# Eight-core macaron block: order of the first FFN tiles and weight splits, unit size at the end of the scan, and the place of the inverse deviation in the second FFN

## The diff under test

In the first FFN all three gate tiles of the first piece get their high by high products first; before, the first tile was finished before the next was begun. The router's scores are turned after all three tiles. ACT takes `h_high` ahead of the SiLU table load and the high halves of pieces 2 to 4 earlier in its list; DVE takes the low half of piece 3 ahead of the first product, and those of pieces 4 and 5 one place earlier. The first small constants are loaded once x has landed. In the scan the last two batches go by units, on DVE and POOL, and DVE multiplies both units of the last batch by r. In the second FFN h is x minus its mean, without the inverse deviation; this enters as the scale of SiLU and of the router's tanh, and in the product with U.

```diff
             pool.wait_ge(r_out, 1)
-            for b in range(BATCHES):
+            for b in range(SPLIT_AT + 1):                     # SPLIT_AT = BATCHES - 2
...
+                if b < SPLIT_AT:
+                    nc.gpsimd.tensor_tensor(by_unit(rs(b)), by_unit(state[:, b % 2]), all_units(r_t[:]),
+                                            ALU.mult).then_inc(rs_done, 1)
+                else:
+                    for u in range(UB):
+                        pool.wait_ge(scan_done, SPLIT_AT + u + 1)
+                        nc.gpsimd.tensor_tensor(by_unit(rs(b))[:, u], by_unit(state[:, b % 2])[:, u], r_t[:],
+                                                ALU.mult).then_inc(rs_done, 1)
...
+            act.wait_ge(x_loaded[OWN], 16)
             act.dma_start(cst[:, 0:C_ROUTE_END], c_d[:, 0:C_ROUTE_END]).then_inc(route_c_loaded, 16)
...
             norm_root(N_F1)
+            h_high(False)
             load_table(0, ACT.Silu)
-            h_high(False)
             piece_high(1)
+            piece_high(2)
             route(False)
-            piece_high(2)
+            piece_high(3)
             silu(0)
+            sigmoid(False)
             silu(1)
-            piece_high(3)
-            sigmoid(False)
             it_high(0)
+            piece_high(4)
             it_high(1)
-            piece_high(4)
...
             piece_low(2)
+            piece_low(3)
             product(0)
-            route(False, lambda: piece_low(3), lambda: None, lambda: product(1))
+            route(False, lambda: None, lambda: None, lambda: product(1))
             it_low(0)
+            piece_low(4)
             it_low(1)
-            piece_low(4)
+            piece_low(5)
             product(2)
-            piece_low(5)
...
-            for b in range(1, BATCHES - 1):
+            for b in range(1, SPLIT_AT):
                 outer(b + 1)
                 scan(b, 0, UB)
...
+            outer(BATCHES - 1)
+            for b in range(SPLIT_AT, BATCHES):
+                for u in range(UB):
+                    scan(b, u, 1)
             for u in range(UB):
-                scan(BATCHES - 1, u, 1)
-            last_times_r()
+                last_times_r(u)
...
             norm_stats(N_F2, x[:, OWN, :])
-            norm_scale(N_F2, x[:, OWN, :], h[:, 1, :], ln_h)
+            dve.wait_ge(ln_mv, N_F2 + 1)
+            nc.vector.tensor_scalar(h[:, 1, :], x[:, OWN, :], mv[:, N_F2 % 2, 0:1], None, ALU.subtract).then_inc(ln_h, 1)
+            norm_rstd(N_F2)
+            nc.vector.tensor_scalar(half_rstd[:], rstd[:, N_F2 % 2:N_F2 % 2 + 1], 0.5, None,
+                                    ALU.mult).then_inc(rstd_halved, 1)
...
+                    nc.scalar.activation(sil[:, s % SR, 0:n], G[s % 2][:, 0:n], ACT.Silu,
+                                         scale=rstd[:, N_F2 % 2:N_F2 % 2 + 1]).then_inc(sil_done, 1)
...
+                    nc.vector.scalar_tensor_tensor(out=inter_of(s), in0=U[s % 2][:, 0:n],
+                                                   scalar=rstd[:, N_F2 % 2:N_F2 % 2 + 1], in1=sil[:, s % SR, 0:n],
+                                                   op0=ALU.mult, op1=ALU.mult).then_inc(inter_done, 1)
...
+            def first_gates():
+                def tile_of(n):
+                    out = half(G[0], 0) if n == 2 else half(G[1], n)
+                    return out, *(columns(part, 0, GATE)[:, :, n * P:(n + 1) * P] for part in (w_hi, w_lo))
+                pe.wait_ge(first_hi_done, 1)
+                pe.wait_ge(h_hi_done, 1)
+                for n in (2, 0, 1):
+                    out, hi, lo = tile_of(n)
+                    for k in range(K):
+                        nc.tensor.matmul(out, hi[:, k], h_hi[:, k, :], start=(k == 0 and n != 1), stop=False)
+                for n, s in ((2, 0), (0, None), (1, 1)):
+                    out, hi, lo = tile_of(n)
+                    wait_split(pe, piece_of(0, GATE))
+                    for k in range(K):
+                        nc.tensor.matmul(out, lo[:, k], h_hi[:, k, :], start=False, stop=False)
+                    pe.wait_ge(h_lo_done, 1)
+                    for k in range(K):
+                        mm = nc.tensor.matmul(out, hi[:, k], h_lo[:, k, :], start=False, stop=(k == K - 1 and n != 0))
+                    if s is not None:
+                        mm.then_inc(g_done, 1)
...
-                    if (b, u) == (BATCHES - 1, UB - 1):
-                        pe.wait_ge(rs_last, 1)
+                    if b == BATCHES - 1:
+                        pe.wait_ge(rs_last, u + 1)
                     else:
-                        pe.wait_ge(rs_done, b + 1)
+                        pe.wait_ge(rs_done, b + 1 + u * (b == SPLIT_AT))
...
-            gate_up(0, GATE)
-            gate_up(1, GATE, turn_score)
+            first_gates()
+            turn_score()
             gate_up(0, UP)
```

More of the change, by code:

```diff
@@ L86 @@
 BATCHES = D // UB
+SPLIT_AT = BATCHES - 2
 C_BIAS = 0
@@ L207, in macaron @@
         mv = sb("mv", [P, 2, 2])
+        half_rstd = sb("half_rstd", [P, 1])
         sd = sb("sd", [P, 2])
@@ L293, in macaron @@
                              "it_hi_done", "it_lo_done", "down_done"))
-        ffn_added = sem("ffn_added")
+        ffn_added, rstd_halved = sem("ffn_added"), sem("rstd_halved")
         (ha_done, ha_pre, xx_done, xx_pre_done, xm_done, xm_pre_done, xm_g_done, pre_scaled, g_scaled, ru_done,
@@ L426, in _ @@
                     pool.wait_ge(sum_done, b - RS + 1)
-                units = 1 if b == BATCHES - 1 else UB
-                nc.gpsimd.tensor_tensor(by_unit(rs(b))[:, 0:units], by_unit(state[:, b % 2])[:, 0:units],
-                                        all_units(r_t[:])[:, 0:units], ALU.mult).then_inc(rs_done, 1)
+                if b < SPLIT_AT:
[6 more added lines that the diff above has]
+                                                ALU.mult).then_inc(rs_done, 1)
                 if b == 0:
@@ L479, in route @@
                     act.wait_ge(g_done, STEPS_1 + 1)
+                    act.wait_ge(rstd_halved, 1)
                     nc.scalar.activation(tanh_again[:, 0, :], G[STEPS_1 % 2][:, I * N_SHARED:I * N_SHARED + E], ACT.Tanh,
-                                         scale=0.5).then_inc(tanh_done, 1)
+                                         scale=half_rstd[:]).then_inc(tanh_done, 1)
                 else:
@@ L509, in silu @@
                 n = width(s)
-                nc.scalar.activation(sil[:, s % SR, 0:n], G[s % 2][:, 0:n], ACT.Silu).then_inc(sil_done, 1)
+                if s < STEPS_1:
+                    nc.scalar.activation(sil[:, s % SR, 0:n], G[s % 2][:, 0:n], ACT.Silu).then_inc(sil_done, 1)
+                else:
+                    act.wait_ge(ln_rstd, N_F2 + 1)
+                    nc.scalar.activation(sil[:, s % SR, 0:n], G[s % 2][:, 0:n], ACT.Silu,
+                                         scale=rstd[:, N_F2 % 2:N_F2 % 2 + 1]).then_inc(sil_done, 1)
             def it_high(s):
@@ L731, in product @@
                 n = width(s)
-                nc.vector.tensor_tensor(inter_of(s), sil[:, s % SR, 0:n], U[s % 2][:, 0:n],
-                                        ALU.mult).then_inc(inter_done, 1)
+                if s < STEPS_1:
+                    nc.vector.tensor_tensor(inter_of(s), sil[:, s % SR, 0:n], U[s % 2][:, 0:n],
+                                            ALU.mult).then_inc(inter_done, 1)
+                else:
+                    nc.vector.scalar_tensor_tensor(out=inter_of(s), in0=U[s % 2][:, 0:n],
+                                                   scalar=rstd[:, N_F2 % 2:N_F2 % 2 + 1], in1=sil[:, s % SR, 0:n],
+                                                   op0=ALU.mult, op1=ALU.mult).then_inc(inter_done, 1)
             def scale_here(s):
@@ L966, in own_values, with last_times_r @@
                 nc.vector.tensor_tensor(own, by_k(half(Y[1], 0)), v_t, ALU.mult).then_inc(own_done, 1)
[L968 to L973, removed]
+            def last_times_r(u):
+                b = BATCHES - 1
+                dve.wait_ge(scan_done, SPLIT_AT + UB + u + 1)
+                dve.wait_ge(sum_done, b - RS + 1)
+                nc.vector.tensor_tensor(by_unit(rs(b))[:, u], by_unit(state[:, b % 2])[:, u], r_t[:],
+                                        ALU.mult).then_inc(rs_last, 1)
             between = {1: (prefix_keys,), 3: (mask_state,), 4: (own_values,)}
@@ L1053, in turn_score, with gate_up @@
                 mm.then_inc(score_turned, 1)
-            def gate_up(s, gu, amid=None):
+            def first_gates():
[18 more added lines that the diff above has]
+                        mm.then_inc(g_done, 1)
+            def gate_up(s, gu):
                 bank, done, free = ((G, g_done, sil_done), (U, u_done, inter_done))[gu]
@@ L1064, in gate_up @@
                         hi, lo = (columns(part, c, gu)[:, :, at:at + P] for part in (w_hi, w_lo))
[L1065 to L1079, removed]
                         wait_split(pe, piece_of(c, gu))
```

## What the kernel has to compute

```python
x = x + 0.5 * ffn(layernorm(x))
x = x + attn(layernorm(x))
x = x + 0.5 * ffn(layernorm(x))

def layernorm(x):                  # over 256 channels
    return (x - mean(x)) / sqrt(var(x) + eps)

def ffn(h):                        # 16 experts of 176, 2 shared ones
    scores = sigmoid(h @ gate_weight.T)      # router: 2 of 4 groups, then 6 experts
    comb = normalised scores of the chosen experts * 2.5
    for e in range(16):
        out += comb[:, e] * ((silu(h @ gate[e].T) * (h @ up[e].T)) @ down[e].T)
    return out + (silu(h @ sg.T) * (h @ su.T)) @ sd.T

def attn(x):                       # 16 heads of 16
    r, k, v = x_mixed @ W.T ...; g = sigmoid(x_mixed @ Wg.T)
    S = w * S + k v^T              # scan over 256 tokens
    o = r (S_before + u * k v^T)
    return layernorm((o * g) @ Wo.T) * ln_w + ln_b
```

## Baseline

| what | value |
|---|---|
| time, median of 3 (lowest to highest) | 130.77 us (130.43 to 131.19) |
| profiled execution, its own time | 130.62 us |
| its span on the slowest core | 128.8 us |
| PE busy | 118.9 us, 92% |
| DVE busy | 83.2 us, 65% |
| ACT busy | 61.6 us, 48% |
| POOL busy | 41.8 us, 32% |
| PE busy in 7 to 24 us | 14.69 us |
| PE busy in 30 to 56 us | 25.87 us |
| PE busy in 81 to 91 us | 8.72 us |
| PE busy in 91 to 97 us | 5.23 us |
| granted clock of PE, mean of each core | 1.0 |

### Its profile

How to read it: one execution, slowest core, us unless ns; L and a number is a source line. 1 busy time by engine, 2 the same in 40 slices (tenths; PEclk the granted TensorE clock), 3 DMA queues, 4 the chain that set the end, 5 groups by cost and what they waited for, 6 DMA issues and landing times.

```text
span 128.8 us, 2338 instructions; the slowest of 8 cores (127.8 to 128.8 us)
## 1 busy us (share of the span) xinstructions
PE 118.9 (92%) x860; PEld 110.1 (85%) x860; DVE 83.2 (65%) x169; ACT 61.6 (48%) x115; POOL 41.8 (32%) x50
## 2 busy tenths in 40 slices
PE   5969996999999999998998999997889999999991
PEld 5949996999899999998896899875689888998991
DVE  0686899669796677757367699996364664440441
ACT  3559157595743963354498769500017313131320
POOL 4010000472515443243732268878000042133100
PEclk9999999999999999999999999999999999999999
DMA  4899972774788327991000000000000000000001
GB/s 98 192 281 287 301 279 66 189 235 164 183 266 262 107 41 234 271 313 45 5 0 0 0 0 0 5 3 0 0 3 0 5 0 0 0 0 0 5 0 41
DMA packets 4187, 12.50 MB, mean 97 GB/s; under 512 B 592, under 2 KB 1232, under 8 KB 4048
## 3 DMA queue, kind: packets, MB, share of 16 engines
q1 hardware_dynamic: 3888, 12.19, 32.1%
q10 hardware_dynamic: 288, 0.16, 0.4%
HBM read 12.22 MB, written 0.13 MB: 96 GB/s over the span
## 4 chain that ended last, share of the span: by engine, by line
PE 37%; POOL 18%; issue 18%; DVE 13%; ACT 6%; DMA 5%; SPq 0%; POOLq 0%; DVEq 0%; ACTq 0%
POOL sil L392 12%; PE G L1090 5%; DMA raw<-in_w 5%; PE U L1090 5%; PE Y L1033 4%; POOL raw L428 4%; PE Y L1035 4%; PE Y L1034 4%; DVE w_lo L712 3%; PE G L1094 2%; PE U L1094 2%; PE T L1106 2%; POOL sil L428 2%; PE G L1142 2%; PE Y L1196 2%
## 5 line engine op out<-in xcount | busy, mean ns | idle before, releaser
L392 POOL TENSOR_TENSOR sil<-sil,cb 128x512 f32<-128x512 f32 (+1 forms) x11 | 16.9, 1538 | 38.0 <-ACT sil L510 22.0
L712 DVE TENSOR_TENSOR w_lo<-raw,w_hi 128x1024 fp32r<-128x1024 f32 (+2 forms) x21 | 22.9, 1104 | 1.4 <-ACT w_hi L503 1.4
L1033 PE MATMUL Y<-w_hi,turned_sb 128*128 128x256 f32 x75 | 21.9, 292 | 2.0 <-DVE w_lo L712 1.6
L510 ACT ACTIVATE sil<-G 128x512 f32<-128x512 f32 (+2 forms) x21 | 11.6, 554 | 23.6 <-PE G L1035 14.3
L1034 PE MATMUL Y<-w_hi,turned_sb 128*128 128x256 f32 x75 | 21.0, 279 | 0.0
L1035 PE MATMUL Y<-w_lo,turned_sb 128*128 128x256 f32 x75 | 21.0, 279 | 0.0
L503 ACT CAST w_hi<-raw 128x1024 fp32r<-128x1024 f32 (+2 forms) x20 | 19.0, 972 | 1.1 <-DMA raw<-in_w 1.0
L523 ACT CAST turned_sb<-T 128x512 fp32r<-128x512 f32 (+2 forms) x21 | 11.3, 539 | 16.0 <-PE T L1106 8.9
L1033 PEld LDWEIGHTS Y<-w_hi,turned_sb 128*128 128x128 f32 x75 | 14.2, 189 | 3.0 <-DVE turned_sb L758 2.1
L732 DVE TENSOR_TENSOR T<-sil,U 128x512 f32<-128x512 f32 (+1 forms) x14 | 8.9, 638 | 10.2 <-POOL sil L392 10.1
L758 DVE TENSOR_TENSOR turned_sb<-T,turned_sb 128x512 fp32r<-128x512 f32 (+2 forms) x21 | 13.2, 630 | 3.2 <-ACT turned_sb L523 3.2
(11 more groups left out here) (176 smaller groups left out, 261.6 us busy)
## 6 DMA issues: line engine op xcount, KB each, us to landing
raw<-in_w SPq DMA_DIRECT2D x15, 512.0 KB, 5.4
aw<-in_aw SPq DMA_DIRECT2D x1, 1280.0 KB, 10.7
raw<-in_w SPq DMA_DIRECT2D x3, 384.0 KB, 6.6
raw<-in_w SPq DMA_DIRECT2D x3, 256.0 KB, 3.7
cst<-in_consts SPq DMA_DIRECT2D x1, 514.5 KB, 6.7
x<-in_x ACTq DMA_DIRECT2D x1, 128.0 KB, 3.2
x<-in_x SPq DMA_DIRECT2D x1, 128.0 KB, 3.0
power_t<-in_decay_rows SPq DMA_DIRECT2D x1, 128.0 KB, 7.0
```

Of the source, the lines that this page charges most:

```text
L392: nc.gpsimd.tensor_tensor(by, by, weight, ALU.mult).then_inc(scaled_done, 1)
L510: nc.scalar.activation(sil[:, s % SR, 0:n], G[s % 2][:, 0:n], ACT.Silu).then_inc(sil_done, 1)
L712: nc.vector.tensor_tensor(piece(w_lo, i), raw[:, i % RAW, 0:n], piece(w_hi, i).bitcast(F32), ALU.subtract).then_inc(lo_done, 1)
L1033: nc.tensor.matmul(out, m_h, w_h, start=first, stop=False)
```

## Measured

Run time went down by 0.83%.

The changed kernel takes 129.85 us (median of 6 executions, 129.75 to 129.96) against 130.84 us for the kernel before (130.43 to 131.19). The ratio is 0.9917, 95% interval 0.9901 to 0.9933, so 0.99 us is won where 2.1 us were forecast. On a second chip it took 130.38 against 131.21 us, ratio 0.9944 (0.9917 to 0.9970).

What follows compares the result with a forecast made beforehand. PE was taken as nearly always busy between three places where it waits for DVE or POOL. Front 1.1 + scan 0.55 + norm 0.5 - tail 0.1 = about 2.1 us, from 130.77 to 128.7 us, range 127.9 to 129.6.

Steps and rivals of the forecast that it cites:

- Front: First FFN up to the first down product: routing chain about 0.5 us earlier, larger low half behind piece 4; gain 1.1 us.
- PE's stream: Gate and up stream of the first FFN: four high products fill PE's wait for piece 0, shortening it about 0.4 us.
- Scan: Last eight records: PE's 0.57 us wait for POOL goes, both DVE products end before PE asks; gain 0.55 us.
- Norm: Last norm: h starts at once after the mean instead of after root and reciprocal; gain 0.5 us.
- tail: End of the kernel: the product with U takes a slightly dearer form, costing perhaps 0.1 us.
- The way to the other side: Late high half of piece 3 stalls DVE's routing chain and PE; about 2.8 us lost, 131.5 us; chance of slower 0.03.

## Review

### Why the prediction was wrong

The prediction was 128.7 us with 127.9 to 129.6; measured were 129.85 us. The direction was right. The norm's gain came in full, the scan's in part and the front's not at all, and the front is the main step that failed.

**The main cause of the measured gain is the last norm.** Leaving the inverse deviation out of h, as the only change to the kernel before, took 130.50 against 131.21 us, ratio 0.9945 (0.9926 to 0.9965): 0.71 of the 0.83 us that the whole change gave on the same chip, and 0.59 of the 0.74 us that the traces show. It counts in full because everything after the last norm waits for h: root and reciprocal left the chain of waits, and the first gate product of the second FFN starts 1.44 instead of 2.03 us after the mean's end.

**Front: 1.1 us forecast, 0 measured.** The argument was that the first down product waits 1.24 us for the low half of weight piece 4, so whatever brings that split forward is won. It had two terms, 0.5 and 0.7 us, which make 1.2 where the prediction has 1.1. The second, that the larger low half of a product now comes behind piece 4, held: from the end of the routing chain to the first down product it is 1.35 instead of 1.94 us on the mean of the eight cores. The first, that the routing chain starts about 0.5 us earlier because the high half of piece 2 is cast ahead of the tanh and piece 3 is split right behind it, is the step that failed. It came out with the wrong sign: the chain ended at 18.80 instead of 18.31 us.

Two things were wrong in it. DVE's wait for the high half of piece 2 was laid to the tanh ahead of it on ACT, but in the trace before ACT itself waited for the transfer of piece 2, 0.10 to 0.56 us on seven of the eight cores, and with the tanh out of the way the cast started at 10.11 instead of 9.84 us, and at 9.92 us with the new wait and the SiLU table load out of its way too. Piece 3 is no earlier either: its split starts at 12.78 us against 12.84 before, and with the SiLU table load, or that and the new wait, moved out of ACT's way it still starts at 12.7. So the transfers left nothing to bring forward. And the first product and the router's choice, which used to run before piece 3 was ready, now ran behind it. On every core the rest of the chain went on 1.69 us after the start of piece 3's split instead of 1.14, so 0.55 us went straight onto the chain to the first down product. With the heads of ACT's and DVE's lists put back and only pieces 4 and 5 in their new places, the kernel took 129.69 us against 130.38 for the changed one on the same chip, 0.69 us less, and the chain ended 0.70 us earlier. Piece 3's place was put back together with the rest of the heads and never alone, so what shows it to be the cause is the traces, not a run of its own.

**PE's stream: 0.4 us shorter forecast, first product with U 1.1 us later.** The high products did fill the wait for piece 0, but the first product with U starts at 11.85 instead of 10.71 us. The transpose of the scores, behind which the U products stand, needs a tanh that now comes behind the cast of piece 2, and PE stands idle before it for 0.92 us in the mean, where it had 0.02. With the tanh put ahead of that cast the U products start at 11.41 us against 11.96 in the changed kernel on the same chip. The prediction gave ACT's new wait for x no term. It keeps the automatic table load of the root (1.28 us) from running while x is on its way: the root ends 2.2 instead of 1.5 us after x lands, and the first gate product starts at 8.07 instead of 7.40 us. None of this set the changed kernel's time, since DVE's chain came last anyway, by 0.16 to 0.86 us: with the tanh alone put ahead of piece 2 the kernel took 130.27 against 130.38 us. That slack is thin. With ACT's wait alone taken out PE paused 2.28 us on one core, its granted clock then fell to 0.50 from 12 to 14 us, and PE came last at the first down product on four cores; two executions took 130.29 and 130.60 us.

**Scan: 0.55 us forecast, 0.20 measured.** PE's 0.57 us wait for POOL went away as said. The step that failed is that the two DVE products end before PE asks for them, sized at 0.43 us each. POOL, done earlier with its share, starts its addition of ln_b 0.11 to 0.12 us before DVE's first product, and the overlap stretches that product: 890 ns against 411 for the second. With the addition held back until both products are made, both are short again (402 and 418 ns), and the stretch from the first FFN to the last head sum fell by another 0.5 us, from 25.26 to 24.76. That is read from four cores at full granted clock; the other four held 0.83, so that kernel has no time to compare.

**Norm: 0.5 us forecast, 0.59 measured; tail -0.1 forecast, -0.05 measured.** These terms held. The product with U did become dearer, 751 instead of 689 ns for 128x512, and most of that is hidden.

The way to the other side that the prediction named was a late piece 3, a stalled transpose of the scores and about 2.8 us lost in front. The transpose did stall, by 0.92 us; piece 3 was not late. The front lost its gain, not 2.8 us.

### What to carry to other kernels

Before moving a split or a cast forward, find out when its transfer lands, and on all cores, not on the slowest alone: work that stood ahead of it in an engine's list may have been running in its waiting time for nothing, and moves onto the chain when the order is turned. A wait put ahead of a DMA issue also holds back what the same engine does next, here an automatic table load that used to be hidden. And when an engine is freed earlier, look at which of its next instructions will now run beside which one of its neighbour.

### What the runs showed of the hardware

A table load of ACT lasted 1.28 us in each trace, and the small activation behind it started at once (8.57 + 1.28 = 9.85, it starts at 9.86 us). The Trainium skill, page "ScalarE: Activation LUTs", section "What ACT_TABLE_LOAD costs", gives about 1283 ns for the load, with which the trace agrees. It gives about 1380 ns more to drain; the rows leave no room for that, with the cast ahead of the load ending at 8.55 and the activation behind it starting at 9.86 us, and the measurement decides.

In the profile of the kernel with POOL's addition held back, cores 0, 1, 6 and 7 took 139.0 to 139.5 us and the others 126.7 to 127.4. Windows of core 0, with the granted clock third from the end:

```profile
7.00:14.00 7.00, 5.76 (x47) 5.37 (x46) 5.25 (x7) 5.56 (x8) 0.70 (x1) 1.00 0.98 305
14.00:24.00 10.00, 10.00 (x80) 10.00 (x79) 9.54 (x32) 5.52 (x10) 0.59 (x1) 0.86 0.76 209
24.00:40.00 16.00, 16.00 (x122) 16.00 (x121) 11.87 (x14) 10.60 (x16) 5.89 (x5) 0.81 0.72 191
```

The clock fell between 14 and 24 us, while PE had no gap, and stayed at 0.81 to the end, which is neither of the two levels of 1.2 and 2.4 GHz. The Trainium skill, page "TensorE: Matmul & The Clock Gate", section "Seeing it yourself", tells of a current limiter that takes a whole die to 13/16 (0.8125). The level agrees. The extent does not, and the measurement decides: here it was one pair of cores on each die, with the other pair at 0.998 or more. What decides whether a kernel meets it was not tested.
